# Windowed positional attention: shifts by one int16 addition, and another order of ScalarE's work

## The diff under test

The clamp of the positions no longer falls along the row: `cap` is the constant TM instead of a ramp, `g_sig` holds the gate itself instead of the gate less one, and the ramp is added after the rounding, in int16. The shift is then one addition in place of an add-and-minimum of two neighbours. GpSimd casts `near` instead of `shift`. The rows of these tiles shrink from 171 to 162 elements; those of the table in PSUM stay at 171. In ScalarE's list the slope's copy and the first head's exponentials move ahead; the V copy and the second head's exponentials move into the next step, behind the first turned copies. TensorE's V product moves there too.

```diff
-        g_sig = sb("g_sig", [P, R, W])
-        near = sb("near", [P, R, W], I16)
-        masks = sb("masks", [P, NB, R, W], I16)
+        g_sig = sb("g_sig", [P, R, W2])        # W2 = H1 + 1 = 162
+        near = sb("near", [P, R, W2], I16)
+        masks = sb("masks", [P, NB, R, W2], I16)
...
-                pool.iota(cap[:], pattern=[[0, R], [-1, W]], base=TM, channel_multiplier=0,
-                          allow_small_or_imprecise_dtypes=True).then_inc(const_done, 1)
+                pool.memset(cap[:], float(TM)).then_inc(const_done, 1)
...
-                    pool.tensor_copy(shift_f[:, :, 1:H1], shift[:, :, 1:H1]).then_inc(shift_f_ready, 1)
+                    pool.tensor_copy(near_f[:, :, 1:H1], near[:, :, 1:H1]).then_inc(near_f_ready, 1)
...
-                    dve.scalar_tensor_tensor(out=shift[:, :, 1:H1], in0=near[:, :, 0:HOT], scalar=1.0, in1=near[:, :, 1:H1],
-                                             op0=ALU.add, op1=ALU.min).then_inc(shift_ready, 1)
+                    dve.tensor_tensor(shift[:], near[:], ramp[:].unsqueeze(1).to_broadcast([P, R, W2]), ALU.add
+                                      ).then_inc(shift_ready, 1)
...
-                    dve.scalar_tensor_tensor(out=rows[:, :, 1:H1][:, :, ::-1], in0=stay[:, :, ::-1], scalar=1.0,
-                                             in1=rows[:, :, 0:HOT][:, :, ::-1], op0=ALU.add,
-                                             op1=ALU.mult).then_inc(gain_ready, 1)
+                    dve.tensor_tensor(rows[:, :, 1:H1][:, :, ::-1], stay[:, :, ::-1], rows[:, :, 0:HOT][:, :, ::-1],
+                                      ALU.mult).then_inc(gain_ready, 1)
...
-                    act.activation(g, g, ACT.Copy, bias=-0.5, scale=0.5).then_inc(g_ready, 1)
+                    act.activation(g, g, ACT.Relu, bias=half[:], scale=0.5).then_inc(g_ready, 1)
...
                     if done:
                         keep_turned(p - 2, 0, (0, 1))
+                        keep_v(p - 2)
+                        exponentials(p - 2, 1, (k + 1) % 3)
                     if soon:
                         keep_scores(p + 1, (k + 1) % 3, 0)
...
                         squash(p + 1, (k + 1) % 3)
+                    if exists(p):
+                        keep_slope(p)
                     if done:
                         keep_weighed(p - 2, 1)
-                    if exists(p):
-                        keep_slope(p)
+                    if exists(p - 1):
+                        exponentials(p - 1, 0, (k + 2) % 3)
+                    if done:
+                        keep_output(p - 2, 1)
                     if soon:
                         centre(p + 1)
-                    if done:
-                        keep_output(p - 2, 1)
-                    if exists(p - 1):
-                        exponentials(p - 1, 0, (k + 2) % 3)
                     if exists(p + 2):
                         keep_qk(p + 2, (k + 2) % 3)
-                    if exists(p - 1):
-                        keep_v(p - 1)
-                        exponentials(p - 1, 1, (k + 2) % 3)
...
                     if done:
                         turn(p - 2, 0, (0, 1))
+                        project_v(p - 2)
...
                         output(p - 2, 1)
-                    if exists(p - 1):
-                        project_v(p - 1)
```

More of the change, by code:

```diff
@@ L892, in cope_window_phase @@
     W = 171
+    W2 = H1 + 1
     R = 2 * TB
@@ L923, in cope_window_phase @@
         probs = sb("probs", [P, 2, TB, TB, P])
-        g_sig = sb("g_sig", [P, R, W])
-        lead = sb("lead", [P, R, W])
-        near = sb("near", [P, R, W], I16)
-        shift = sb("shift", [P, R, W], I16)
-        shift_f = sb("shift_f", [P, R, W], BF16)
-        masks = sb("masks", [P, NB, R, W], I16)
+        g_sig = sb("g_sig", [P, R, W2])
+        lead = sb("lead", [P, R, W2])
+        near = sb("near", [P, R, W2], I16)
+        shift = sb("shift", [P, R, W2], I16)
+        near_f = sb("near_f", [P, R, W2], BF16)
+        ramp = sb("ramp", [P, W2], I16)
+        half = sb("half", [P, 1])
+        masks = sb("masks", [P, NB, R, W2], I16)
         slope = sb("slope", [P, R, HOT])
@@ L943, in cope_window_phase @@
         y_sb = sb("y", [P, 2, TB, P])
-        cap = sb("cap", [P, R, W], BF16)
+        cap = sb("cap", [P, R, W2], BF16)
         keep = sb("keep", [P, R, W], BF16)
@@ L962, in cope_window_phase @@
         lead_ready, reach_kept, near_ready, shift_ready = sem("lead_r"), sem("reach"), sem("near_r"), sem("shift_r")
-        shift_f_ready, short_ready = sem("shift_f_r"), sem("short_r")
+        near_f_ready, short_ready = sem("near_f_r"), sem("short_r")
         mask_ready, slope_step, slope_kept = sem("mask_r"), sem("slope_s"), sem("slope_k")
@@ L1031, in _ @@
                 pool.memset(flat(keep[:]), 0.0).then_inc(const_done, 1)
-                pool.iota(cap[:], pattern=[[0, R], [-1, W]], base=TM, channel_multiplier=0,
-                          allow_small_or_imprecise_dtypes=True).then_inc(const_done, 1)
+                pool.memset(cap[:], float(TM)).then_inc(const_done, 1)
                 pool.memset(kT[:], 0.0).then_inc(const_done, 1)
                 pool.memset(g_sig[:], 0.0).then_inc(const_done, 1)
-                pool.memset(shift[:], 0).then_inc(const_done, 1)
+                pool.iota(ramp[:], pattern=[[1, W2]], base=0, channel_multiplier=0,
+                          allow_small_or_imprecise_dtypes=True).then_inc(const_done, 1)
                 pool.wait_ge(const_done, 7)
@@ L1039, in _ @@
                 pool.memset(keep[:, :, 1:H1], 1.0).then_inc(const_done, 1)
-                pool.memset(shift_f[:, :, 0:1], -1.0).then_inc(const_done, 1)
+                pool.memset(near_f[:, :, 0:1], -1.0).then_inc(const_done, 1)
+                pool.memset(half[:], 0.5).then_inc(const_done, 1)
                 pool.memset(g_sig[:, :, 0:1], 4.0 * S).then_inc(const_done, 1)
-                pool.wait_ge(const_done, 11)
+                pool.wait_ge(const_done, 12)
                 def scatter(p):
@@ L1059, in steps_and_fraction @@
                     pool.sem_inc(pool_wait_carried, 1)
-                    pool.tensor_copy(shift_f[:, :, 1:H1], shift[:, :, 1:H1]).then_inc(shift_f_ready, 1)
+                    pool.tensor_copy(near_f[:, :, 1:H1], near[:, :, 1:H1]).then_inc(near_f_ready, 1)
                     pool.wait_ge(gain_ready, p + 1)
-                    pool.wait_ge(shift_f_ready, p + 2)
+                    pool.wait_ge(near_f_ready, p + 2)
                     pool.sem_inc(pool_wait_carried, 1)
-                    pool.tensor_tensor(stay[:], shift_f[:, :, 0:HOT], shift_f[:, :, 1:H1], ALU.subtract).then_inc(stay_ready, 1)
+                    pool.tensor_tensor(stay[:], near_f[:, :, 0:HOT], near_f[:, :, 1:H1], ALU.subtract).then_inc(stay_ready, 1)
                     pool.wait_ge(reach_kept, p + 1)
@@ L1067, in steps_and_fraction @@
                     pool.wait_ge(risen, p + 1)
-                    pool.tensor_tensor(frac[:], lead[:, :, 1:H1], shift_f[:, :, 1:H1], ALU.add).then_inc(frac_ready, 1)
+                    pool.tensor_tensor(frac[:], lead[:, :, 1:H1], near_f[:, :, 1:H1], ALU.add).then_inc(frac_ready, 1)
                     pool.wait_ge(short_ready, p + 2)
@@ L1117, in _ @@
                                           ALU.subtract).then_inc(table_step, 1)
-                dve.wait_ge(const_done, 11)
+                dve.wait_ge(const_done, 12)
                 dve.wait_ge(zeroed, 2)
@@ L1126, in positions @@
                     dve.wait_ge(lead_ready, p + 2)
+                    dve.wait_ge(near_f_ready, p + 1)
+                    dve.sem_inc(wait_carried, 1)
                     dve.tensor_scalar(flat(near[:]), flat(lead[:]), -1.0, 0.5, ALU.mult, ALU.add).then_inc(near_ready, 1)
                     dve.wait_ge(near_ready, p + 2)
-                    dve.wait_ge(shift_f_ready, p + 1)
-                    dve.sem_inc(wait_carried, 1)
-                    dve.scalar_tensor_tensor(out=shift[:, :, 1:H1], in0=near[:, :, 0:HOT], scalar=1.0, in1=near[:, :, 1:H1],
-                                             op0=ALU.add, op1=ALU.min).then_inc(shift_ready, 1)
+                    dve.tensor_tensor(shift[:], near[:], ramp[:].unsqueeze(1).to_broadcast([P, R, W2]), ALU.add
+                                      ).then_inc(shift_ready, 1)
                     dve.wait_ge(shift_ready, p + 2)
@@ L1208, in _ @@
                 start_at_one(act, counted, (wqk_loaded, wv_loaded, wout_loaded, pe_loaded, xb_loaded))
-                act.wait_ge(const_done, 11)
+                act.wait_ge(const_done, 12)
                 def keep_qk(p, k):
@@ L1325, in _ @@
                 pe.wait_ge(table_step, 3 + 2 * (1 + -(-HOT // TM)))
-                pe.wait_ge(const_done, 11)
+                pe.wait_ge(const_done, 12)
                 pe.wait_ge(zeroed, 2)
```

## The computation

```python
G = sigmoid(sim)                                  # sim = q k^T * scale
P = minimum(flip(cumsum(flip(G))), T_MAX - 1)     # T_MAX = 64
E = einsum('bnc,ct->bnt', q, pos_emb)
w = P - floor(P)
sim = sim + w * E[ceil(P)] + (1 - w) * E[floor(P)]
out = softmax(sim) @ v                            # then heads joined, @ Wout + b_out
```

## The kernel as it stood

| what | value |
|---|---|
| time, median of 3 (lowest to highest) | 3145.76 us (3143.7 to 3152.1) |
| the profiled execution: its time, its span | 3143.88 us, 3142.1 us |
| busy TensorE, VectorE, ScalarE, GpSimd | 83%, 82%, 63%, 46% |
| VectorE's addition L1178 starts, of two steps in turn | 1007.99 us, 1035.95 us |
| ScalarE's slope copy L1262 starts, of the same steps | 999.87 us, 1027.57 us |

### One profiled run, no edit

One profiled execution on the slowest core, in us unless ns is written; L12 is line 12 of the kernel. 1 busy time (PEld: TensorE's weight loads), 2 busy tenths in 40 slices (PEclk: granted clock), 3 DMA queues, 4 the chain that ended last, 5 costly groups with the idle time before them and its releaser, 6 DMA issues. The chain is left out here.

```text
span 3142.1 us, 48034 instructions
## 1 busy us (share of the span) xinstructions
PE 2609.3 (83%) x12387; PEld 1611.9 (51%) x12388; DVE 2579.9 (82%) x3168; ACT 1969.8 (63%) x3945; POOL 1460.7 (46%) x1329
## 2 busy tenths in 40 slices
PE   4688888888888888888888865995479999998997
PEld 3354545454545444544454544664345555556984
DVE  5799999999999999999999981567668888884556
ACT  2488777887777887778877762442245555553321
POOL 2356555566555565555665550007223333331276
PEclk9889999989998989999999987998689999999999
DMA  6000000000000000000000003112421111112552
GB/s 259 17 26 25 21 20 25 25 25 24 20 23 25 25 25 19 23 25 25 25 23 20 25 20 99 48 54 79 141 86 43 40 42 39 41 38 77 163 152 69
DMA packets 214178, 157.15 MB, mean 50 GB/s; under 512 B 45916, under 2 KB 187986, under 8 KB 212690
## 3 DMA queue, kind: packets, MB, share of 16 engines
q1 hardware_dynamic: 201810, 131.05, 13.7%
q0 software_dynamic: 12288, 25.19, 2.8%
HBM read 80.37 MB, written 58.72 MB: 44 GB/s over the span
## 5 line engine op out<-in xcount | busy, mean ns | idle before, releaser
L1153 DVE COPY_PREDICATED cw_table_ps<-cw_masks,cw_table_ps 128x1024 f32<-128x1024 int16 (+5 forms) x384 | 540.7, 1408 | 51.2 <-DVE cw_table_ps L1153 0.7
L1353 PE MATMUL cw_scores_ps<-cw_kT,cw_qT 128*128 128x512 f32 x1024 | 552.0, 667 | 25.5 <-ACT cw_kT L1220 17.8
L1372 PE MATMUL cw_turn_ps<-ident,cw_probs 128*128 128x128 f32 x2048 | 317.5, 305 | 181.9 <-ACT cw_probs L1280 113.2
L1234 ACT COPY cw_logits<-cw_scores_ps 128x1024 f32<-128x1024 f32 x256 | 259.2, 1012 | 293.4 <-PE cw_scores_ps L1353 293.4
L1852 ACT ACTIVATE la_probsT<-la_turned_ps 128x512 f32<-128x512 f32 x512 | 292.6, 599 | 236.1 <-PE la_turned_ps L1889 226.6
L1372 PEld LDWEIGHTS cw_turn_ps<-ident,cw_probs 128*128 128x128 f32 x2048 | 253.5, 155 | 322.1 <-issue 161.7
L1806 DVE TENSOR_REDUCE la_neg_max<-la_scores_ps 128x1 fp32r<-128x512 f32 x512 | 331.2, 679 | 92.6 <-PE la_scores_ps L1880 80.4
L1280 ACT ACTIVATE cw_probs<-cw_logits,cw_neg_max 128x512 f32<-128x512 f32 x512 | 364.0, 727 | 11.8 <-DVE cw_neg_max L1160 8.9
L1060 POOL CAST cw_shift_f<-cw_shift 128x1280 bf16<-128x1280 int16 x64 | 80.1, 1251 | 588.6 <-DVE cw_masks L1137 588.6
L1353 PEld LDWEIGHTS cw_scores_ps<-cw_kT,cw_qT 128*128 128x128 f32 x1024 | 199.5, 215 | 189.3 <-issue 153.7
L1160 DVE TENSOR_REDUCE cw_neg_max<-cw_logits 128x4 f32<-128x2048 f32 x128 | 290.4, 2270 | 0.0
(11 more groups left out here) (241 smaller groups left out, 5274.7 us busy)
## 6 DMA issues: line engine op xcount, KB each, us to landing
cw_x_batch<-xn_T SPq DMA_DIRECT2D x64, 256.0 KB, 2.4
expert_x<-attn_out SPq DMA_DIRECT2D x6, 2048.0 KB, 28.5
ex_x_in<-expert_x SPq DMA_DIRECT2D x48, 256.0 KB, 3.1
expert_y<-ex_y_out SPq DMA_DIRECT2D x48, 256.0 KB, 2.2
cw_wout<-Wout_dram SPq DMA_DIRECT2D x256, 32.0 KB
la_k_parts<-latent_k SPq DMA_DIRECT2D x96, 64.0 KB, 1.9
la_q_parts<-latent_q SPq DMA_DIRECT2D x384, 16.0 KB
expert_x<-attn_out SPq DMA_DIRECT2D x5, 1024.0 KB, 10.7
```

Source lines behind the costliest of these rows:

```text
L1153: dve.copy_predicated(rows[:, :, far + 1:H1][:, :, ::-1], masks[:, i, :, far + 1:H1][:, :, ::-1], rows[:, :, 1:H1 - far][:, :, ::-1]).then ...
L1234: act.copy(logits[:, k, b:R:TB, :], scores_ps[:]).then_inc(logits_ready, 1)
L1353: op = pe.matmul(scores_ps[:, h, :], qT[:, k, b * P:(b + 1) * P], kT[:, h], start=True, stop=True)
L1372: op = pe.transpose(turn_ps[:, c % 2, b * P:(b + 1) * P], probs[:, h, b, c], core.ident[:])
```

## Measured

Faster: a run takes 1.5% less time than it did.

| | before | after |
|---|---|---|
| time, median of 4 (lowest to highest) | 3147.07 us (3143.7 to 3152.1) | 3099.7 us (3098.11 to 3100.57) |
| the profiled execution's span | 3142.1 us | 3096.4 us |
| ratio, with 95% interval | | 0.9848 (0.9831 to 0.9865) |

The kernel is 1.5% faster. The spans differ by 45.7 us. In the rows DVE is VectorE, ACT ScalarE, PE TensorE, POOL GpSimd. VectorE's last work on a pair, the addition of the table's result to the logits (L1178 before, L1181 after), starts 64 times, first at 115.04 us before and 112.92 after, last at 1872.91 and 1831.58. So the start gave 2.1 us, the 63 steps between the first and the last addition 39.2 us, and all that follows the last addition 4.4 us. A mean step, from one addition to the next, fell from 27.90 to 27.28 us.

A forecast was written before the change was run, and what follows sets the result against it. VectorE's work was taken as the limit, with a ScalarE-TensorE ring almost as long: 1.0 us a pair saved over 64 pairs gives 3082 us, the ring's 0.4 us alone 3120; likeliest 3092 us, range 3070 to 3124.

The forecast's parts named there:

- VectorE's saving of 1.0 us a pair: VectorE's work per pair: shift 0.7 us less, scan 0.16, masks 0.16, plus rounding; 64 us in 64 pairs, giving 3082 us.
- The ring as a second limit: ScalarE and TensorE form a ring almost as long as VectorE's work, so VectorE may not stay the limit.
- The ring 0.4 us shorter at low clock: Turning starts right after the first scores; about 0.4 us less in the ring; alone, 26 us gain, 3120 us.
- Up to 1.9 us if the clock rises: The ring of ScalarE and TensorE gets up to 1.9 us shorter if TensorE's low granted clock, 0.56, rises.
- The likeliest case lies nearer to VectorE's limit: Whole kernel: 3092 us, between 3082 us if VectorE stays the limit and 3120 us with 0.4 us alone.
- The way to a slower kernel: Head of the step: first scores' copy and table held back 1 us a pair, giving 3200 us; chance of slower 0.05.

## Review

### Why the prediction was right, and where it was off

The prediction gave 3092 us, from 3070 to 3124, and faster; the kernel takes 3099.7 us, 47 us less than before. The main cause of the measured outcome: VectorE's work a pair fell by 0.96 us, from 27.9 to 26.9 us, and the new order shortened the ring of ScalarE and TensorE (a closed chain in which each waits for the other's result once a step) enough that two thirds of it could show, a mean step of 27.28 us in place of 27.90. With the arithmetic alone the kernel took 3136.4 us and with the order alone 3141.69, beside 3145.7 us of the kernel before; the halves are worth 9.3 and 4.0 us, together they give 47.

Two terms below: "the addition" is VectorE's last work on a pair, from which a step is counted, and "the first scores" are the first of the four groups of score products that TensorE makes for a pair.

- **VectorE's saving of 1.0 us a pair: right.** The steps that nothing else holds are 26.93 us long. The int16 addition took 0.834 us against an estimate of 0.8 (saving 0.66), the scan 2.851 in place of 3.001 (0.15), the six masks together 2.53 in place of 2.64 (0.11 of a forecast 0.16), the rounding 0.835 in place of 0.873 (0.04). The gain's product stayed as it was, 1.493 for 1.487. The Trainium skill, "VectorE: DVE Perf Modes", section "What auto-detection actually checks", lets an addition of two 16-bit tensors run at two results a cycle. With the fixed cycles in that page's section "Side-by-side: where the cycles go for N=2048 bf16", an estimate from the Trainium skill for 1296 elements is about 0.84 us, and the trace agrees with 0.834.
- **The ring as a second limit: right, and it was the one that held in two steps of three.** With the new arithmetic in the old order VectorE waited 16.1 us in 600 for ScalarE to copy the slope out of a tile that VectorE overwrites next, and a step took 27.79 us. With the new order it takes 27.45 or 27.54 us when the first scores run at half clock.
- **The ring 0.4 us shorter at low clock, since the turning (transposing) of the probabilities can start right after the first scores: the path right, the size nearly.** In the old order the turning waited for ScalarE's turned copies, behind the second head's exponentials. Before, it started 3.57 us after the addition even where the first scores had ended 2.1 us earlier; with the new arithmetic in the old order it started at 3.78 us, whether the first scores took 1.98 or 3.62 us, and the step stayed at 27.79. In the new order it follows them without a wait, at 2.18 us when they run at full clock and at 3.77 to 3.86 at half. At half clock a step lost 0.25 to 0.34 us (27.79 less 27.54 and 27.45). ScalarE's gate instruction grew by 0.086 us, 1.372 for 1.286, which the prediction did not have; both sides of that difference hold the longer one, so it does not explain what is missing from 0.4, and no run here shows what does. The instruction gained an operand, a column of one half as its bias. The Trainium skill, "ScalarE: Activation LUTs", section "What ACT_TABLE_LOAD costs", puts such an operand at about 93 ns; the trace is near that, though the function changed too and no run here separates the two.
- **"Up to 1.9 us if the clock rises": right in kind.** With TensorE kept busy in its pauses by repeated products the clock stayed full, every step took 26.9 to 27.0 us and the kernel 3080.36 us. VectorE's work is then the limit, and ScalarE waited for it 0.48 us a step (10.5 us in 22 steps). So the ring by itself was about 26.5 us, 1.3 us less than 27.79: an estimate from these waits.
- **The step that was mis-sized is the mix of the two limits.** "The likeliest case lies nearer to VectorE's limit" meant 54 us; the steps gave 39.2 us, since only one in three reached 26.93. The sum also left out what the two ends gave. The setup is 1.26 us shorter: TensorE's first product of this stage, which waits for GpSimd to fill the constant tiles, starts at 68.05 us instead of 69.31. After the last pair the first head's exponentials no longer stand behind the previous pair's output and start 14.77 us after the last addition instead of 18.51; all that follows this addition is 4.4 us shorter, and with the order alone it was 4.1 us shorter. Without these 5.7 us the time would have been some 3105 us, so part of the closeness to 3092 is luck.
- **The way to a slower kernel (the V product and the second exponentials at the head of the step hold back the first scores' copy and the table by 1 us a pair): half of it occurred.** The first scores' copy does start later after the addition, 4.66 to 4.74 us for 3.90 before, but TensorE's table products follow at 3.05 us in the steps at full clock and at 4.84 to 5.00 in those at half, for 4.54 before in most steps, and VectorE needs them only at 9 us.

### What to carry to other kernels

When the busiest engine has no idle time, look at who waits for it, and how little: if another ring of engines waits for it by only some hundredths of a microsecond a step (here 0.8 us in 600 us), that ring is a second limit, and work taken off the first engine comes back as a wait. Undo each half of a change by itself; halves worth 9 and 4 us can be worth 47 together. Look at steps one by one: here a mean of 27.28 us hid steps of two kinds, and their difference named the cause. And the order of the work can decide whether a clock counts: with the turning held by ScalarE a step took 27.79 us at full clock as at half, and without that wait 26.93 at full and about 27.5 at half.

### What the runs showed of the hardware that was not expected

In the changed kernel TensorE fell to half its clock, 1.2 for 2.4 GHz, in two steps of three, though its pauses were short: none ahead of the first scores was longer than 2.4 us, and turning and the V product lay between them. After pauses of 1.74 and 1.56 us the first scores ran at full clock and took 1.98 us; after pauses of 1.74 and 1.65 us, in another step, they took 3.52 us, so the pauses of one step don't decide it. When TensorE repeated its V product and the second output projection there, and turned an identity, the pauses were 0.41, 1.00 and 0.68 us, the clock was 1.00 over 600 us, and the kernel took 3080.36 us: work thrown away on TensorE made the kernel 19 us faster than the changed one. Which of the repeated products is needed for it wasn't tried.
